# Graph attention on eight cores: adjacency stored in load order, and a running maximum in four stages

## The chip, the cores and the metric

The kernel runs on the 8 cores of one Trainium2 chip (trn2). Each core computes its own 1024 rows of the output, and no core waits for another. The metric is the device time of the slowest core, in microseconds (us). A profile shows one execution; its span reaches from a core's first instruction to its last.

## The reference, cut to what matters

x is 8192 x 128, adj is 8192 x 8192 (int32, few ones, the diagonal among them), W is 128 x 128.

```python
Wh = h @ W_w.T
si = Wh @ a1
sj = Wh @ a2
e = si[:, None] + sj[None, :]
e = jnp.where(e >= 0, e, NEG_SLOPE * e)          # NEG_SLOPE = 0.2
alpha = softmax(jnp.where(adj == 0, -1e9, e), axis=1)
agg = alpha @ Wh
elu = jnp.where(agg > 0, agg, jnp.expm1(agg))
out = layer_norm(h + elu, gamma, beta)
```

## The kernel before, in words

A core's 1024 rows are turned so that it needs a 1024-wide strip for each of the 8192 neighbours. The neighbours are cut into 64 tiles of 128. For tile t the adjacency strip is 128 partitions x 1024 int32 (512 KB), and the features are x tile t (128 x 128, kept with one more column for the sum of the weights).

**The factored softmax.** exp of the leaky score is written as a product: the neighbour's factor q scales its features (ScalarE, `scale_tile`, L473), and one weight per pair is max(P, g) times the mask. P depends on the row and on the running maximum, g on the neighbour. VectorE makes the weights of a tile in one instruction (`weights`, L618): the maximum of P (in PSUM) and g, and then an unsigned minimum with the bits of the adjacency entry. TensorE multiplies the weights by the scaled features and adds into PSUM (`product`, L302): 8 blocks of 128 rows for each tile, two MATMUL records for a block in fp32.

**Stages of the maximum.** The scores of all neighbours would be needed for one maximum, and the features come in over the first half of the run. So the maximum is a running one, in stages: tiles 0 to 15, 16 to 39, and 40 to 63 (`STAGES`, L37). Ahead of a stage, VectorE reduces the scores known so far (`part_max`), TensorE turns the column (`column_max`, L308), VectorE reduces again (`whole_max`, L582), makes the gaps (L587), the rises (L601, two halves) and the leaky terms and their drop (L605 to L613). ScalarE then makes g, q and the new P (L432, into the other PSUM buffer: p_two and p_one take turns) and, at the boundary, multiplies the eight accumulators by the shrink factor (`rescale`, L467). TensorE's first tile of the stage waits for that in four parts. `MAX_AT` says at which tile `part_max` stands; `whole_max` stands two tiles later on VectorE, and `column_max` one tile later on TensorE.

**The loads.** All are issued by SyncE's DMA queue, in one order written out by `loads_of` (L46): 16 groups of 4 x tiles (258 KB each, each one contiguous in HBM, 2064 bytes a partition), the adjacency of tiles 0 to 15 one tile at a time (512 KB, 4096 bytes a partition), tiles 16 to 51 in pairs (1 MB, 8192 bytes a partition), and tiles 52 to 63 in two spans, first columns 0 to 639 of each ("b", 320 KB), then columns 640 to 1023 of each ("c", 192 KB). `X_AT` sets where an x group stands: {t: n} puts group n ahead of the adjacency of tile t + 1, and its scores (`score`, L566, four tile scores of a group) ahead of tile t + 1 on VectorE.

In HBM the adjacency lies as `adj_t[NT // 2, P, 2, ROWS]`: for each pair of tiles and each partition, both tiles' rows side by side (8192 bytes). A pair load reads one unbroken 1 MB. A single-tile load reads 4096 bytes out of every 8192; a "b" or "c" piece reads 2560 or 1536 bytes out of every 8192.

adj_sb holds 20 tiles, the weights ring 12. A load of tile 20 or later waits until VectorE has used the tile that lay in its place. VectorE's tile t waits for its load and, from tile 12 on, for TensorE's tile t - 12. TensorE's tile t waits for VectorE's weights and ScalarE's scaled features.

**The end.** TensorE takes the b spans of tiles 52 to 57, then waits until VectorE has done all twelve b spans (`end_ready`), finishes blocks 0 to 4, then does the c spans. Blocks that are finished go through transpose, projection, ELU and layer norm in four parts, the first three beside the products.

Of the kernel before, what the change touches and what calls it, by code (L numbers as in the profile page):

```python
# [7 lines left out]
I32 = mybir.dt.int32  # L8
# [6 lines left out]
P = 128  # L15
N = 8192
D = 128
ROWS = N // CORES
NT = N // P
# [5 lines left out]
OWN = ROWS // P  # L25
# [3 lines left out]
BUFS = 20  # L29
# [3 lines left out]
SPANS = [(0, 5), (5, OWN)]  # L33
AHEAD = 4
FIRST_PAIR = 16

STAGES = [(0, 16), (16, 40), (40, NT)]  # L37

XB = 4
GROUPS = [(t, XB) for t in range(0, NT, XB)]  # L40
FIRST_GROUPS = STAGES[0][1] // XB
X_AT = {1: 4, 3: 5, 5: 6, 7: 7, 9: 8, 10: 9, 17: 10, 20: 11, 23: 12, 26: 13, 30: 14, 34: 15}
MAX_AT = {10: 1, 34: 2}


def loads_of():  # L46

    order = [f"x{n}" for n in range(FIRST_GROUPS)] + ["a0", "tail"]
    for t in range(1, FIRST_PAIR):
        if t - 1 in X_AT:  # L50
            order.append(f"x{X_AT[t - 1]}")
        order.append(f"a{t}")
    for t in range(FIRST_PAIR, NT - ENDS, 2):
        for before in (t - 1, t):
            if before in X_AT:
                order.append(f"x{X_AT[before]}")
        order.append(f"a{t}")
    for c in range(len(SPANS)):
        order += [f"{'bc'[c]}{t}" for t in range(NT - ENDS, NT)]
    return order  # L60


PARTS = [(0, 3), (3, 5), (5, 7), (7, 8)]


def stage_of(t):

    return next(s for s, (t0, t1) in enumerate(STAGES) if t < t1)


def part_of(b):

    return next(k for k, (b0, b1) in enumerate(PARTS) if b < b1)


def gat_kernel(nc, x_flat, adj_t, a_and_w, w_t_and_rows, out):

    ctx = ExitStack()
    with ctx:  # L79
        def sb(name, shape, dt=F32):  # L80
            return ctx.enter_context(nc.sbuf_tensor(name, shape, dt))

        def ps(name, shape):
            return ctx.enter_context(nc.psum_tensor(name, shape, F32))

        def sem(name):
            return ctx.enter_context(nc.semaphore(name))

        adj_sb = sb("adj_sb", [P, BUFS, ROWS], I32)
# [16 lines left out]
        g_cols = sb("g_cols", [P, NT])  # L106
        top = sb("top", [P, 2 * len(STAGES)])
        si_cols = sb("si_cols", [P, OWN])
        lift = sb("lift", [P, len(STAGES), OWN])
        leak = sb("leak", [P, len(STAGES), OWN])  # L110
        drop = sb("drop", [P, len(STAGES), OWN])
        shrink = sb("shrink", [P, len(STAGES), OWN])
# [9 lines left out]
        p_one = ps("p_one", [P, ROWS])  # L122
        p_two = ps("p_two", [P, ROWS])
# [7 lines left out]

        def max_ps_of(s):

            return (p_two, p_one, p_two)[s][:, 512:512 + P]


        turn_ps = [(p_one, p_one, p_two, p_one)[k][:, 0:512] for k in range(len(PARTS))]
        proj_ps = [(p_one, p_one, p_two, p_one)[k][:, 512:1024] for k in range(len(PARTS))]

        w_loaded = sem("w_loaded")  # L140
        x_loaded = [sem(f"x_loaded{n}") for n in range(len(GROUPS))]
# [4 lines left out]
        one_loaded = [sem(f'one_loaded{k}') for k in range(FIRST_PAIR)]  # L146
# [51 lines left out]
        def acc_of(b):  # L198

            k = part_of(b)  # L200
            n = b - PARTS[k][0]
            return acc[:, k, n * DB:(n + 1) * DB]

        def blocks_of(k, bank):

            count = PARTS[k][1] - PARTS[k][0]
            return bank[:, 0:count * D].rearrange("p (b k) -> p b k", k=D)
# [5 lines left out]
        def span(c):  # L213

            return slice(SPANS[c][0] * P, SPANS[c][1] * P)

        def end_sem(t, c):

            return (early_loaded, late_loaded)[c][t - (NT - ENDS)]
# [7 lines left out]
        @block.sync  # L227
        def _(sp):
            def load_x(n):
                first, count = GROUPS[n]  # L230
                rows = x_flat[first * P * DB:(first + count) * P * DB].rearrange("(p c) -> p c", p=P)
                sp.dma_start(x_sb[:, first:first + count, :].rearrange("p b k -> p (b k)"), rows).then_inc(  # L232
                    x_loaded[n], 16)

            def load_one(t):
                sp.dma_start(adj_sb[:, t, :], adj_t[t // 2, :, t % 2, :]).then_inc(one_loaded[t], 16)  # L236

            def load_adj(t):
                if t >= BUFS:

                    sp.wait_ge(e_ready, t + 1 - BUFS + 1)
                sp.dma_start(adj_sb[:, t % BUFS:t % BUFS + 2, :].rearrange("p a r -> p (a r)"),
                             adj_t[t // 2, :, :, :].rearrange("p a r -> p (a r)")).then_inc(
                    adj_loaded[t % BUFS // 2], 16)

            def load_end(t, c):

                if c == 0:

                    sp.wait_ge(e_ready, t - BUFS + 1)  # L250
                sp.dma_start(adj_sb[:, t % BUFS, span(c)], adj_t[t // 2, :, t % 2, span(c)]).then_inc(end_sem(t, c), 16)

            def load_tail():
                sp.dma_start(wgb_sb[:, :], w_t_and_rows).then_inc(tail_loaded, 16)  # L254

            def store(k):
                b0, b1 = PARTS[k]

                sp.wait_ge(out_ready, b1)
                rows = out[b0 * P:b1 * P, :].rearrange("(b p) k -> p b k", p=P)  # L260
                sp.dma_start(rows, work[:, b0:b1, :]).then_inc(out_stored, 16)

            sp.dma_start(aw_sb[:, :], a_and_w).then_inc(w_loaded, 16)
            for load in loads_of():
                if load == "tail":
                    load_tail()
                elif load[0] == "x":
                    load_x(int(load[1:]))
                elif load[0] in "bc":
                    load_end(int(load[1:]), "bc".index(load[0]))  # L270
                elif int(load[1:]) < FIRST_PAIR:
                    load_one(int(load[1:]))
                else:
                    load_adj(int(load[1:]))
            for k in range(len(PARTS)):
                store(k)

            sp.wait_ge(out_stored, 16 * len(PARTS))

        @block.tensor  # L280
        def _(pe):
# [23 lines left out]
            def column_max(s):  # L305

                pe.wait_ge(top_part, s + 1)
                nc.tensor.matmul(max_ps_of(s), top[:, 2 * s:2 * s + 1].broadcast_to([P, P]), ident[:, :],  # L308
                                 start=True, stop=True).then_inc(max_done, 1)
# [77 lines left out]
            for t in range(NT - ENDS):  # L387
                if t - 1 in MAX_AT:
                    column_max(MAX_AT[t - 1])
                if t == 2:  # L390
# [32 lines left out]
        def _(act):  # L423
# [11 lines left out]
            def factors(s):  # L435
                t0, t1 = STAGES[s]

                act.wait_ge(gap_ready, s + 1)
                nc.scalar.activation(g_cols[:, t0:t1], gap[:, t0:t1], ACT.Exp,  # L439
                                     scale=1.0 - SLOPE).then_inc(g_ready, 1)  # L440
                nc.scalar.activation(q_cols[:, t0:t1], gap[:, t0:t1], ACT.Exp, scale=SLOPE).then_inc(q_ready, 1)
# [74 lines left out]
            act.wait_ge(rows_wide, 1)  # L516
            nc.scalar.copy(wide_sb[:, :, :].rearrange("p n k -> p (n k)"), wide_ps).then_inc(rows_ready, 1)
            act.wait_ge(rows_ready, 1)
            for s in (1, 2):
                t0, t1 = STAGES[s]  # L520
                factors(s)
                p_half(s, 0)
                p_half(s, 1)
                join(s)
                for t in range(t0, t0 + AHEAD):
                    scale_tile(t)
                rescale(s)
                for t in range(t0 + AHEAD, t1):
                    scale_tile(t)
# [18 lines left out]
        def _(dve):  # L548
# [21 lines left out]
            def part_max(s):  # L570
                t1 = STAGES[s][1]

                dve.wait_ge(scored, t1 // XB)
                nc.vector.reduce_max(top[:, 2 * s:2 * s + 1], s_cols[:, 0:t1], AX_X).then_inc(top_part, 1)
# [146 lines left out]
            for t in range(1, NT - ENDS):  # L721
                if t - 1 in X_AT:
                    score(X_AT[t - 1])
                if t - 1 in MAX_AT:
                    part_max(MAX_AT[t - 1])
                if t == 4:
                    leaky(0)
                if t - 3 in MAX_AT:
                    s = MAX_AT[t - 3]
                    whole_max(s)  # L730
# [51 lines left out]
def build_program(nc):  # L782

    def given(name, shape, dt=F32):
        return nc.dram_tensor(name, shape, dt, kind="ExternalInput").ap()

    x_flat = given("x_flat", [NT * P * DB])
    adj_t = given("adj_t", [NT // 2, P, 2, ROWS], I32)
    a_and_w = given("a_and_w", [D, 2 + D])
    w_t_and_rows = given("w_t_and_rows", [D, D + 2])  # L790
    out = nc.dram_tensor("out", [ROWS, D], F32, kind="ExternalOutput").ap()
    gat_kernel(nc, x_flat, adj_t, a_and_w, w_t_and_rows, out)


# [29 lines left out]
```

## Time and profile before

| What | us |
|---|---|
| Median of 3 runs | 154.75 (154.08 to 156.09) |
| The profiled execution's own time | 153.75 |
| Span of its slowest core | 151.9 (all cores 150.9 to 151.9) |
| PE busy, DVE busy, ACT busy | 132.7, 113.9, 39.1 |
| HBM read | 37.91 MB, 253 GB/s over the span |

Engines: PE is TensorE, DVE is VectorE, ACT is ScalarE, SP is SyncE with its queue SPq. L302 is line 302 of the kernel. The page's table above is of one of two cores with a span of 151.9; the rows below are of the other one, core 2. "Idle before, releaser" is the time that an engine waited ahead of an instruction, and what ended it. GB/s is what the core's DMA engines moved in a stretch. The time of the whole execution is 1.85 us longer than the span.

### The profile page before, as it was taken

To read this page: it belongs to the slowest core of one execution; us is meant where nothing else is said; L and a number is where in the kernel's file an instruction comes from. 1 tells how busy PE (TensorE), PEld (TensorE's weight loads), DVE (VectorE), ACT (ScalarE), POOL (GpSimd) and SP (SyncE) were. 2 spreads that over 40 slices of the span, in tenths; PEclk is the share of its full clock that TensorE was granted. 3 is DMA by queue.
4 is the path that set the end of the run, shared out by engine and by line. 5 is a ranking of instruction groups with operands and counts; after the bars stand their busy time and mean duration, and the time that the engine had idled before them with its cause. 6 is when DMAs were issued, how large, how long until landed. Compare 5 with 4: busy or idle time off the path is not lost.

```text
span 151.9 us, 2917 instructions; the slowest of 8 cores (150.9 to 151.9 us)
## 1 busy us (share of the span) xinstructions
PE 132.7 (87%) x1106; PEld 125.6 (83%) x1106; DVE 113.9 (75%) x296; ACT 39.1 (26%) x127; POOL 4.1 (3%) x12
## 2 busy tenths in 40 slices
PE   4969999949569987999999999999999999989800
PEld 2637898939469987999999999999999999979700
DVE  0598888677388865987886999987996997068283
ACT  3018900000017892000000025892000000270430
POOL 2000000000000000000000000000000000003011
PEclk9999999999999999999999999999999999999985
DMA  5889999999999999999999999999999940001101
GB/s 112 189 198 337 371 309 239 291 356 232 284 395 357 317 289 308 335 344 345 329 344 342 330 347 356 334 308 282 331 341 281 315 170 13 0 0 53 37 0 52
DMA packets 12046, 38.63 MB, mean 254 GB/s; under 512 B 1280, under 2 KB 4096, under 8 KB 9728
## 3 DMA queue, kind: packets, MB, share of 16 engines
q1 hardware_dynamic: 12032, 38.44, 79.9%
q8 instruction: 9, 0.15, 0.4%
q14 instruction: 5, 0.04, 0.1%
HBM read 37.91 MB, written 0.52 MB: 253 GB/s over the span
## 4 chain that ended last, share of the span: by engine, by line
PE 53%; DMA 30%; SPq 7%; DVE 3%; ACT 2%; issue 2%; POOL 0%; POOLq 0%; DVEq 0%
PE acc L302 52%; DMA adj_sb<-adj_t 30%; SPq L236 4%; SPq L232 3%; DVE wgt L618 1%; ACT work L495 1%; PE p_one L368 1%; ACT agg L501 1%; POOL rstd L768 0%; PE p_one L356 0%; POOLq L79 0%; PE p_two L368 0%; SPq L254 0%; DVE agg L665 0%; DVE stats L673 0%
## 5 line engine op out<-in xcount | busy, mean ns | idle before, releaser
L302 PE MATMUL acc<-x_sb,wgt 128*128 128x129 f32 x896 | 103.4, 276 | 6.2 <-DVE wgt L618 6.2
L302 PEld LDWEIGHTS acc<-x_sb,wgt 128*128 128x128 f32 x896 | 101.3, 192 | 7.8 <-DVE wgt L618 7.5
L618 DVE SCALAR_TENSOR_TENSOR wgt<-p_two,g_cols,adj_sb 128x1024 f32<-128x1024 f32 (+3 forms) x53 | 51.9, 1018 | 11.4 <-DMA adj_sb<-adj_t 10.8
L618 DVE SCALAR_TENSOR_TENSOR wgt<-p_one,g_cols,adj_sb 128x1024 f32<-128x1024 f32 x24 | 30.0, 1280 | 8.2 <-DMA adj_sb<-adj_t 7.0
L473 ACT ACTIVATE x_sb<-x_sb,q_cols 128x128 f32<-128x128 f32 x56 | 17.0, 418 | 0.1
L302 PE MATMUL acc<-own_scaled,wgt 128*128 128x129 f32 x128 | 15.6, 279 | 0.8 <-DVE wgt L618 0.6
L302 PEld LDWEIGHTS acc<-own_scaled,wgt 128*128 128x128 f32 x128 | 14.7, 192 | 1.9 <-DVE wgt L618 1.4
L439 ACT ACTIVATE g_cols<-gap 128x24 f32<-128x24 f32 (+1 forms) x3 | 0.6, 216 | 55.6 <-DVE gap L587 55.6
L566 DVE CUSTOM_DVE_ANT_0 junk<-x_sb,work 128x128 f32<-128x128 f32 x64 | 14.5, 287 | 0.3 <-DMA x_sb<-x_flat 0.3
L480 ACT COPY sums<-acc 128x258 f32<-128x258 f32 (+2 forms) x4 | 1.5, 376 | 31.9 <-PE acc L302 31.9
L290 PE MATMUL acc<-zeros 128*128 128x387 bf16 x24 | 6.6, 419 | 1.9 <-POOL zeros L776 1.9
L768 POOL TENSOR_TENSOR rstd<-var_eps,minus_half 128x2 f32<-128x2 f32 (+2 forms) x4 | 3.0, 739 | 144.7 <-DVE var_eps L684 144.7
L656 DVE SCALAR_TENSOR_TENSOR work<-work,x_sb 128x256 f32<-128x256 f32 (+2 forms) x4 | 1.7, 423 | 6.5 <-ACT work L495 6.5
L554 DVE CUSTOM_DVE_ANT_0 junk<-x_sb,work 128x128 f32<-128x128 f32 x8 | 1.9, 289 | 5.7 <-ACT work L505 5.7
L290 PEld LDWEIGHTS acc<-zeros 128*128 128x128 bf16 x24 | 2.8, 119 | 3.7 <-POOL zeros L776 1.9
L566 DVE DVE_READ_ACCUMULATOR2_ANT s_cols<- 128x1 f32 x64 | 5.3, 83 | 0.0
L467 ACT ACTIVATE acc<-acc,shrink 128x129 f32<-128x129 f32 x16 | 4.3, 359 | 2.1 <-PE acc L302 2.1
L432 ACT ACTIVATE p_two<-agg 128x512 f32<-128x512 f32 x4 | 2.4, 598 | 5.3 <-DVE agg L601 5.3
L297 PEld LDWEIGHTS p_one<-ident,si_cols 128*128 128x128 f32 x16 | 2.2, 212 | 1.3 <-DVE si_cols L554 1.3
L700 DVE SCALAR_TENSOR_TENSOR work<-work,rstd,wide_sb 128x128 f32<-128x128 f32 x8 | 2.5, 348 | 0.9 <-POOL rstd L768 0.8
L297 PE MATMUL p_one<-ident,si_cols 128*128 128x128 f32 x16 | 2.6, 307 | 0.2
L368 PE MATMUL p_one<-wgb_sb,num_t 128*128 128x128 f32 x12 | 2.0, 292 | 0.7 <-ACT num_t L487 0.7
(58 smaller groups left out, 45.3 us busy)
## 6 DMA issues: line engine op xcount, KB each, us to landing
adj_sb<-adj_t SPq DMA_DIRECT2D x18, 1024.0 KB, 26.8
adj_sb<-adj_t SPq DMA_DIRECT2D x16, 512.0 KB, 17.0
x_sb<-x_flat SPq DMA_DIRECT2D x16, 258.0 KB, 17.3
adj_sb<-adj_t SPq DMA_DIRECT2D x12, 320.0 KB, 20.7
adj_sb<-adj_t SPq DMA_DIRECT2D x12, 192.0 KB, 10.9
out<-work SPq DMA_DIRECT2D x2, 128.0 KB, 2.0
out<-work SPq DMA_DIRECT2D x1, 192.0 KB, 3.3
aw_sb<-a_and_w SPq DMA_DIRECT2D x1, 65.0 KB, 1.9
```

The lines of the kernel that those rows point to most:

```text
L232: sp.dma_start(x_sb[:, first:first + count, :].rearrange("p b k -> p (b k)"), rows).then_inc(x_loaded[n], 16)
L236: sp.dma_start(adj_sb[:, t, :], adj_t[t // 2, :, t % 2, :]).then_inc(one_loaded[t], 16)
L290: nc.tensor.matmul(acc[:, n % BANKS, 0:3 * DB], zeros[:, 0:P], zeros[:, :], start=True, stop=True, skip_group_check=True)
L297: mm = nc.tensor.matmul(p_one[:, b * P:(b + 1) * P], si_cols[:, b:b + 1].broadcast_to([P, P]), ident[:, :], start=True, stop=True)
L302: return nc.tensor.matmul(acc_of(b), wgt[:, t % SLOTS, b * P:(b + 1) * P], table_of(t), start=False, stop=t == NT - 1, skip_group_check=True)
L368: mm = nc.tensor.matmul(blocks_of(k, proj_ps[k])[:, b - b0, :], num_t[:, b, :], wt_sb[:, :], start=True, stop=True)
L467: nc.scalar.activation(acc_of(b), acc_of(b), ACT.Copy, scale=shrink[:, s, b:b + 1]).then_inc(rescaled, 1)
L473: nc.scalar.activation(table_of(t)[:, 0:D], x_sb[:, t, 0:D], ACT.Copy, scale=q_cols[:, t:t + 1]).then_inc(scaled, 1)
L566: ins = nc.vector.tensor_tensor_reduce(junk[:, n % 2, k, :], x_sb[:, t, 0:D], v2_row, 1.0, 0.0, ALU.mult, ALU.add, s_cols[:, t:t + 1])
L618: return nc.vector.scalar_tensor_tensor(out=wgt[:, t % SLOTS, part], in0=(p_two, p_one)[s % 2][:, part], scalar=g_cols[:, t:t + 1], in1=ad ...
L700: nc.vector.scalar_tensor_tensor(out=work[:, b, :], in0=work[:, b, :], scalar=rstd[:, b:b + 1], in1=beta_sb[:, :], op0=ALU.mult, op1=ALU.a ...
L768: nc.gpsimd.tensor_tensor(rstd[:, b0:b1], var_eps[:, b0:b1], minus_half[:, b0:b1], ALU.pow).then_inc(rstd_ready, 1)
```

## The change

The adjacency becomes one flat array in which the pieces lie in the order of their loads. Each load, be it a single tile, a pair or a b or c piece, reads one unbroken stretch. Its shape in SBUF, its number of bytes and its rows per partition stay the same.

The stages become four: 0 to 15, 16 to 31, 32 to 47, and 48 to 63. `MAX_AT` puts their maxima at tiles 10, 26 and 42. As a stage needs only the scores up to its last tile, the x groups are spread further: groups 4 to 7 stand ahead of tiles 2, 5, 8 and 11 (before, groups 4 to 9 stood ahead of tiles 2, 4, 6, 8, 10 and 11), and the last group stands ahead of tile 42's pair (before: 34's). p_one and p_two change places in the tail, because the last stage's P is now in p_one.

```diff
-STAGES = [(0, 16), (16, 40), (40, NT)]
+STAGES = [(0, 16), (16, 32), (32, 48), (48, NT)]
-X_AT = {1: 4, 3: 5, 5: 6, 7: 7, 9: 8, 10: 9, 17: 10, 20: 11, 23: 12, 26: 13, 30: 14, 34: 15}
-MAX_AT = {10: 1, 34: 2}
+X_AT = {1: 4, 4: 5, 7: 6, 10: 7, 16: 8, 19: 9, 22: 10, 26: 11, 32: 12, 35: 13, 38: 14, 42: 15}
+MAX_AT = {10: 1, 26: 2, 42: 3}
...
+def pieces_of():
+
+    pieces, first = {}, 0
+    for load in loads_of():
+        if load[0] not in "abc":
+            continue
+        t = int(load[1:])
+        c0, c1 = (0, OWN) if load[0] == "a" else SPANS["bc".index(load[0])]
+        count = 2 if load[0] == "a" and t >= FIRST_PAIR else 1
+        pieces[load] = (first, t, count, c0 * P, c1 * P)
+        first += P * count * (c1 - c0) * P
+    return pieces
...
-            return (p_two, p_one, p_two)[s][:, 512:512 + P]
+            return (p_two, p_one, p_two, p_one)[s][:, 512:512 + P]
-        turn_ps = [(p_one, p_one, p_two, p_one)[k][:, 0:512] for k in range(len(PARTS))]
-        proj_ps = [(p_one, p_one, p_two, p_one)[k][:, 512:1024] for k in range(len(PARTS))]
+        turn_ps = [(p_two, p_two, p_one, p_two)[k][:, 0:512] for k in range(len(PARTS))]
+        proj_ps = [(p_two, p_two, p_one, p_two)[k][:, 512:1024] for k in range(len(PARTS))]
...
+            pieces = pieces_of()
+
+            def piece(load):
+                first, t, count, c0, c1 = pieces[load]
+                return adj_flat[first:first + P * count * (c1 - c0)].rearrange("(p c) -> p c", p=P)
...
-                sp.dma_start(adj_sb[:, t, :], adj_t[t // 2, :, t % 2, :]).then_inc(one_loaded[t], 16)
+                sp.dma_start(adj_sb[:, t, :], piece(f"a{t}")).then_inc(one_loaded[t], 16)
...
-                             adj_t[t // 2, :, :, :].rearrange("p a r -> p (a r)")).then_inc(
+                             piece(f"a{t}")).then_inc(
...
-                sp.dma_start(adj_sb[:, t % BUFS, span(c)], adj_t[t // 2, :, t % 2, span(c)]).then_inc(end_sem(t, c), 16)
+                sp.dma_start(adj_sb[:, t % BUFS, span(c)], piece(f"{'bc'[c]}{t}")).then_inc(end_sem(t, c), 16)
...
-            for s in (1, 2):
+            for s in range(1, len(STAGES)):
```

## Rows read from the trace of the kernel before

**Rows 1.** Waits by engine, core 2: who waited for whom, us in total, times, longest.

```profile
PE acc L302 <- DVE wgt L618: 7.1, 8, 2.2
...
DVE wgt L618 <- DMA adj_sb<-adj_t: 19.6, 19, 2.3
```

**Rows 2.** Timeline of PE, core 2: start, us, instruction, count, idle before and releaser.

```profile
13.88 2.02 PE L302 MATMUL acc<-own_scaled,wgt 128*128 128x129 f32 x16
...
41.31 2.05 PE L302 MATMUL acc<-x_sb,wgt 128*128 128x129 f32 x16 [2.20 <-DVE wgt L618]
44.18 11.24 PE L302 MATMUL acc<-x_sb,wgt 128*128 128x129 f32 x96 [0.82 <-DVE wgt L618]
56.13 31.36 PE L302 MATMUL acc<-x_sb,wgt 128*128 128x129 f32 x272 [0.71 <-DVE wgt L618]
87.33 0.39 PE L308 MATMUL p_two<-ident,top 128*128 128x128 f32 x2
87.55 42.37 PE L302 MATMUL acc<-x_sb,wgt 128*128 128x129 f32 x376
```

**Rows 3.** Chain that ended last, core 2, in order of time: start, us, what.

```profile
30.02 24.68 DMA adj_sb<-adj_t
...
54.80 1.29 DVE wgt L618
...
56.13 31.36 PE acc L302 x272
```

**Rows 4.** Stretches, core 2: busy us and counts by engine, PE clock, DMA share, GB/s.

```profile
8.00:40.00 32.00, 26.16 (x208) 23.25 (x206) 24.36 (x97) 7.64 (x25) 0.00 (x0) 1.00 0.99 283
...
34.00:40.00 6.00, 5.11 (x46) 4.92 (x45) 3.65 (x20) 0.00 (x0) 0.00 (x0) 1.00 0.98 233
40.00:48.00 8.00, 5.87 (x50) 5.68 (x51) 6.34 (x10) 1.13 (x4) 0.00 (x0) 1.00 1.01 365
48.00:64.00 16.00, 15.29 (x131) 14.63 (x130) 12.70 (x27) 9.92 (x35) 0.00 (x0) 1.00 0.99 314
64.00:96.00 32.00, 32.00 (x287) 31.83 (x286) 27.75 (x60) 3.44 (x12) 0.00 (x0) 1.00 1.00 342
104.00:112.00 8.00, 8.00 (x74) 8.00 (x73) 6.71 (x7) 0.00 (x0) 0.00 (x0) 1.00 0.95 320
```

**Rows 5.** DMA traffic, core 2: packets by size, cumulative; issues, KB, us to landing.

```profile
DMA packets 12046, 38.63 MB, mean 254 GB/s; under 512 B 1280, under 2 KB 4096, under 8 KB 9728
...
adj_sb<-adj_t SPq DMA_DIRECT2D x16, 512.0 KB, 18.0
x_sb<-x_flat SPq DMA_DIRECT2D x16, 258.0 KB, 18.5
```

**Rows 6.** Timeline of DVE, core 2: tiles 18 to 23.

```profile
54.80 2.48 DVE L618 SCALAR_TENSOR_TENSOR wgt<-p_one,g_cols,adj_sb 128x1024 f32<-128x1024 f32 x2 [1.71 <-DMA adj_sb<-adj_t]
58.59 1.28 DVE L618 SCALAR_TENSOR_TENSOR wgt<-p_one,g_cols,adj_sb 128x1024 f32<-128x1024 f32 x1 [1.32 <-DMA adj_sb<-adj_t]
60.63 3.70 DVE L618 SCALAR_TENSOR_TENSOR wgt<-p_one,g_cols,adj_sb 128x1024 f32<-128x1024 f32 x3
```

**Rows 7.** Timeline of DVE, core 2, around the third stage and at the end.

```profile
88.06 0.28 DVE L582 TENSOR_REDUCE top<-p_two 128x1 f32<-128x128 f32 x1
...
92.25 1.28 DVE L618 SCALAR_TENSOR_TENSOR wgt<-p_one,g_cols,adj_sb 128x1024 f32<-128x1024 f32 x1
93.46 4.85 DVE L618 SCALAR_TENSOR_TENSOR wgt<-p_two,g_cols,adj_sb 128x1024 f32<-128x1024 f32 x4
...
121.22 8.05 DVE L618 SCALAR_TENSOR_TENSOR wgt<-p_two,g_cols,adj_sb 128x640 f32<-128x640 f32 x14 [1.05 <-DMA adj_sb<-adj_t]
```

**Rows 8.** Timeline of ACT, core 2: the third stage's factors, P and rescaling.

```profile
88.65 0.22 ACT L439 ACTIVATE g_cols<-gap 128x24 f32<-128x24 f32 x1 [30.05 <-DVE gap L587]
...
95.63 2.15 ACT L467 ACTIVATE acc<-acc,shrink 128x129 f32<-128x129 f32 x8 [1.65 <-PE acc L302]
```

More of the change, by code:

```diff
@@ L73, in part_of, with gat_kernel @@
     return next(k for k, (b0, b1) in enumerate(PARTS) if b < b1)
-def gat_kernel(nc, x_flat, adj_t, a_and_w, w_t_and_rows, out):
+def gat_kernel(nc, x_flat, adj_flat, a_and_w, w_t_and_rows, out):
     ctx = ExitStack()
@@ L787, in build_program @@
     x_flat = given("x_flat", [NT * P * DB])
-    adj_t = given("adj_t", [NT // 2, P, 2, ROWS], I32)
+    adj_flat = given("adj_flat", [NT * P * ROWS], I32)
     a_and_w = given("a_and_w", [D, 2 + D])
@@ L791, in build_program @@
     out = nc.dram_tensor("out", [ROWS, D], F32, kind="ExternalOutput").ap()
-    gat_kernel(nc, x_flat, adj_t, a_and_w, w_t_and_rows, out)
+    gat_kernel(nc, x_flat, adj_flat, a_and_w, w_t_and_rows, out)
 def kernel(x, adj, L0_gnn_W_w, L0_gnn_a1, L0_gnn_a2, L0_gnn_gamma, L0_gnn_beta):
@@ L818 @@
         rows = np.concatenate([rows[:, first:], rows[:, :first]], axis=1)
-        adj_t = rows.reshape(ROWS, NT // 2, 2, P).transpose(1, 3, 2, 0)
-        maps.append({"x_flat": x_flat, "adj_t": np.ascontiguousarray(adj_t), **shared})
+        adj_t = rows.reshape(ROWS, NT, P).transpose(2, 1, 0)
+        adj_flat = np.concatenate([adj_t[:, t:t + n, c0:c1].reshape(-1) for _, t, n, c0, c1 in pieces_of().values()])
+        maps.append({"x_flat": x_flat, "adj_flat": adj_flat, **shared})
     results = run_bass_kernel_spmd(nc, maps, core_ids=list(range(CORES))).results
```

## The prediction, as it was put on record

> **What bounds the kernel now.** I began with the waits by engine. TensorE waited 8 times for VectorE's weights, 7.1 us in all, and VectorE waited 19 times for an adjacency load, 19.6 us in all [rows 1]. So the chain behind TensorE's idle time is load, weights, product. The timeline of TensorE then tells where: its first product starts at 13.88, its last wait of that kind ends at 56.13, where 272 and then 376 records follow without a break [rows 2]. The 272 records are 17 tiles of 16 records, up to the column maximum at 87.33 that stands ahead of tile 35, so the wait at 56.13 is the one ahead of tile 18. The chain of waits says the same from the other end: a transfer of adjacency up to 54.70, one weight instruction, and TensorE from 56.13 [rows 3]. From there TensorE sets the pace, with 31.36/17 = 1.84 us a tile.
>
> Had TensorE run at 1.84 us from its first product, tile 18 would have started at 13.88 + 18 x 1.84 = 47.0. So at most 56.13 - 47.0 = 9.1 us can be won from the loads, and all of it lies ahead of tile 18. Whatever the change does to loads after that counts only if it makes them late.
>
> The last view is the table of stretches [rows 4]. The DMA share is 0.95 to 1.01 in each: the DMA engines never idle, SyncE's queue keeps them fed. But what they move differs: 283 GB/s from 8 to 40, with 233 from 34 to 40, then 365 from 40 to 48, 314 from 48 to 64, and 342 from 64 to 96. Single tiles (4096 bytes out of every 8192) fill the stretch up to 40, as the bytes in load order show: 11.2 MB lie ahead of the first pair, and 283 x 32 us = 9.06 MB come in from 8 to 40 alone.
>
> **Part 1, fewer feature bytes ahead of a tile.** By the diff, x groups 8 and 9 leave the first sixteen tiles. Counting the load order, tile 18's pair has 7 x groups beyond the first four ahead of it before and 5 after; tile 22's pair has 8 and 7. A group is 258 KB = 0.264 MB. Two groups at 283 GB/s [rows 4] are 1.87 us, so tile 18's pair lands that much earlier. But the next late load is close: VectorE ends tile 22 at about 60.63 + 2 x 1.23 = 63.1 [rows 6], and TensorE wants it at 56.13 + 4 x 1.84 = 63.5, a margin of 0.4 us. Tile 22 itself comes one group earlier, 0.264 MB at 314 GB/s = 0.84 us. So part 1 alone moves TensorE by 0.4 + 0.84 = 1.2 us, not by 1.87: tile 22 becomes the tile that is waited for. The scores that move with the groups (four instructions each) move into stretches in which VectorE is busy 12.70 of 16 and 27.75 of 32 us [rows 4]; behind them wait only weights that are tiles ahead.
>
> **Part 2, unbroken stretches.** Instructions, bytes and rows are as before; only the place in HBM changes, so the price is a rate. The bounds come from rows 4 and are applied to the 9.06 MB of the stretch from 8 to 40. Worst: 233 GB/s, the worst stretch in the trace, 38.9 us instead of 32, a loss of 6.9. Best: 342 GB/s, the long stretch of pairs, 26.5 us, a gain of 5.5. No change: 0. The nearest stretch with only unbroken pieces, large and small, is 48 to 64, pairs and x groups together, at 314 GB/s: 28.9 us, a gain of 3.1.
>
> Against taking all of that stands the stretch from 104 to 112, where the pieces are broken too (2560 bytes out of every 8192) and come at 320 GB/s [rows 4]: so the breaks alone don't make a load slow. And an x group, which is unbroken, and half as large, takes 18.5 us from issue to landing beside 18.0 us of a single tile [rows 5]. For it stand 233 GB/s on single tiles and 365 GB/s just behind them, where pairs begin. I take half of 3.1, **1.6 us**.
>
> A rule of the Trainium skill speaks against this part: DMA: Bandwidth & Descriptors (Rules for kernel authors) says that the shape of the tile in SBUF decides the descriptors, one for each partition's row, at build time. By that rule an unbroken source would leave every descriptor as it is, and the sum would be that of part 1 alone. The trace agrees with one packet per row: 9472 rows of loads, 256 rows of the two small tables, 1024 rows of output and 1280 small packets are 12032 of the 12046 [rows 5]. The same page (Latency and other measured facts) lists slow reads at power-of-two row pitches of 512 KiB and more, and says to lay tiles out contiguously; a pitch of 8 KB is far below its list, and 320 GB/s at that pitch fits that it isn't slow there.
>
> The tail of the load stream has to come forward as well. From 87.55 TensorE does 17 tiles of 16 records and 6 b spans of 10, 332 records at 42.37/376 = 0.113 us, and then needs all twelve b spans, at 125.0 [rows 2]. VectorE starts the last two of them at 121.22, behind a wait for their load, and ends them at about 122.9 [rows 7]: 2.1 us to spare. A gain up to 2.1 us needs no faster tail; beyond that the whole stream must have become shorter, which part 2 does if it does anything.
>
> **Part 3, a fourth stage.** On TensorE: one more column maximum, 87.55 - 87.33 = 0.22 us [rows 2]. On ScalarE: factors, P and eight rescalings, 2.15 us of these [rows 8], on an engine that is busy 3.44 of 32 us. TensorE's stretch that holds the old third boundary runs at 42.37/376 = 0.113 us a record and the one without at 31.36/272 = 0.115 [rows 2], so the rescaling there cost nothing that can be seen. Bounds for a new one: 0 and the whole 2.15; I take 0.1. VectorE's part: from `whole_max` at 88.06 to the first weights of the new stage at 93.46 are 5.4 us, of which about three weights (3.6 us) are work that it does anyway [rows 7]. TensorE takes 5 tiles, 9.2 us, from the column maximum to the boundary, so the first weights of the new stage are ready with some 2 us to spare; were VectorE to reach tile 45 far ahead, it would stop there until TensorE is at tile 43, and still have that spare time. Sum: **0.3 us** lost. That the boundary of 40 moves to 32 costs nothing new, since the boundary's own time is the same, and tiles 26 to 32 lie behind the last wait. Swapping the two PSUM buffers in the tail has one answer: none, the last stage's P is then in the other one.
>
> **The sum**, against the profiled execution's own 153.75 (1.0 below the median of the runs shown): 1.2 + 1.6 - 0.3 = 2.5 us off, 151.25 in that count, and from the median 154.75 - 2.5 = **152.2 us**.
>
> **The rivals.**
>
> - *Layout does nothing.* The rate from 8 to 40 stays at 283, part 1 and part 3 remain: 154.75 - 1.2 + 0.3 = **153.9**. For it: one packet per row and the broken b pieces at 320. Against: 233 next to 365.
> - *Layout gives the pairs' rate.* 342 from the first tiles on: 5.5 + 1.2 - 0.3 = 6.4, less what TensorE then meets at tiles 20 to 26, where each pair mostly has an x group ahead: 1.31 MB at 342 is 3.8 us against TensorE's 3.7, near nothing a pair, about 1 us in all: 154.75 - 5.4 = **149.3**. For it: 365 GB/s directly behind the singles, with x groups among the loads. Against: nothing in the trace shows small pieces that fast for long.
> - *The dense stretches meet each other (slower).* All cores read their singles in step, now from half the address span at a time. If that brings the rate from 8 to 40 down to 250, between 233 and 283, this takes 36.2 us, 4.2 more: 154.75 + 4.2 - 1.2 + 0.3 = **158.1**. It decides from 283 GB/s down; below 275 it has eaten the 0.9 us of parts 1 and 3, and below 252 the kernel is 2% slower. For it: rates do fall to 233 with every DMA engine busy. Against: the pairs are unbroken and have the best long stretch.
> - *The new stage stalls.* If TensorE waits out the whole rescaling at tile 48, 2.15 us, the forecast becomes 152.2 + 2.1 = **154.3**. Against it, the boundary at 40 shows no such wait.
>
> **How the numbers follow.** Forecast (rate between 288 and 308, time 151.2 to 153.4): 0.37, time 152.2. Layout does nothing: 0.25. Layout at the pairs' rate, from 148 to 151.2: 0.26. Denser reads collide: 0.08. The stage stalls: 0.04. A measurement of this kernel can tell about 2%, that is 3.1 us: faster means below 151.65, slower above 157.85. Faster takes the pairs' case and about a third of the forecast's: 0.38. Slower takes most of the colliding case: 0.06. Within 2%: 0.56. The range of 148.6 to 155.0 leaves out the colliding case, some of the stalls, and the best end of the pairs' case; the forecast's own range is 151.2 to 153.4.
>
> **What would show it.** Part 1: TensorE's last wait for weights should be ahead of tile 20 to 26, no longer 18, and its first sixteen tiles should be done 1 to 2 us earlier. Part 2: the rate from 8 to 40 should be near 298, and the weakest six microseconds in it should be well above 233; if it is 283 the second number of the sum is wrong, if it is 330 or more the pairs' case is right. Part 3: two rescalings at tiles 32 and 48, TensorE's records at 0.113 to 0.115 us through both; a wait for ScalarE there would make it wrong. If TensorE shows waits for weights after tile 52, the tail of the loads has become the bound, and the gain is cut at about 2 us.

## The result, and the profile after

The changed kernel takes 147.46 us (median of 4 runs, 146.83 to 147.63); the kernel before took 154.62 in the runs beside it. The ratio is 0.9515, with a 95% interval of 0.9443 to 0.9587: **faster by 4.85%**, 7.2 us. The forecast was 152.2 with a range of 148.6 to 155.0, so the measured time lies below the range, 1.8 us beyond the rival *layout gives the pairs' rate*. The profiled execution took 146.83 with a span of 145.0; that is 6.9 us less span, and what lies around it is as before (1.8). Executions in which a part of the chip ran slow are left out of all ratios, but the profiled ones of *layout only* and *ends unbroken* below were of that kind (one core's span is 2 to 3 us above the others'), so their rates and spreads are weaker evidence than the rest.

The waits by engine, core 5 (the slowest), say where the 6.9 us come from. Columns: who waited for whom, us in total, times, longest.

```profile
DVE wgt L638 <- DMA adj_sb<-adj_flat: 13.2, 16, 2.0
...
PE acc L322 <- DVE wgt L638: 0.4, 2, 0.2
PE acc L322 <- ACT acc L487: 0.4, 1, 0.4
```

TensorE's 7.1 us of waiting for weights [rows 1] have become 0.4. VectorE still waits 13.2 us for loads, but now far enough ahead of TensorE that almost none of it comes through. One wait is new: 0.4 us for a rescaling.

The stretches of core 5, with the columns of rows 4:

```profile
8.00:40.00 32.00, 30.20 (x256) 28.24 (x255) 29.31 (x92) 9.34 (x31) 0.00 (x0) 1.00 1.01 335
...
34.00:40.00 6.00, 6.00 (x57) 6.00 (x56) 5.58 (x11) 1.70 (x6) 0.00 (x0) 1.00 1.03 340
40.00:48.00 8.00, 7.60 (x66) 7.23 (x65) 6.00 (x13) 6.53 (x24) 0.00 (x0) 1.00 0.99 321
48.00:64.00 16.00, 15.71 (x135) 15.15 (x135) 11.58 (x31) 0.46 (x2) 0.00 (x0) 1.00 1.01 327
64.00:96.00 32.00, 32.00 (x285) 31.67 (x284) 28.57 (x66) 9.01 (x32) 0.00 (x0) 1.00 0.99 337
...
104.00:112.00 8.00, 8.00 (x72) 8.00 (x73) 7.48 (x10) 4.61 (x17) 0.00 (x0) 1.00 0.99 319
```

Beside [rows 4]: the first stretch goes from 283 to 335 GB/s, and the hole of 233 from 34 to 40 is gone (340). So is the burst of 365 behind it. The pairs' long stretch from 64 to 96 is nearly the same (342, now 337), and so are the eight microseconds from 104 to 112, with end pieces that were broken (320) and are unbroken now (319). The experiments show that these eight are too short to judge the end pieces by.

TensorE's timeline, core 5:

```profile
13.87 2.02 PE L322 MATMUL acc<-own_scaled,wgt 128*128 128x129 f32 x16
...
44.23 19.02 PE L322 MATMUL acc<-x_sb,wgt 128*128 128x129 f32 x160 [0.40 <-ACT acc L487]
63.48 2.05 PE L322 MATMUL acc<-x_sb,wgt 128*128 128x129 f32 x16 [0.22 <-DVE wgt L638]
65.37 0.39 PE L328 MATMUL p_two<-ident,top 128*128 128x128 f32 x2
65.75 29.07 PE L322 MATMUL acc<-x_sb,wgt 128*128 128x129 f32 x256
94.66 0.39 PE L328 MATMUL p_one<-ident,top 128*128 128x128 f32 x2
94.88 28.08 PE L322 MATMUL acc<-x_sb,wgt 128*128 128x129 f32 x248
```

Counting 16 records a tile, tile 16 starts at 44.23 and tile 18 at 44.23 + 32 x 19.02/160 = 48.0, against 56.13 [rows 2]: 8.1 of the 9.1 us that the loads could give. Of these, 1.2 are lost again behind it: the 160 records from 44.23 on take 0.119 us each, where the 272 of before took 0.115 from 56.13 on, one wait of 0.2 us follows, and there is one more column maximum. The last wait for weights is ahead of tile 26.

The mean rate is only half of what changed. Each load leaves sixteen completion records, one from each DMA engine, and VectorE's wait ends with the last. For the pair of tile 18 they read in the two traces:

```
us from the span's start      first   middle   last
before (core 2)               46.05   48.86    54.70
after  (core 5)               42.38   43.58    45.31
```

The middle engine is 5.3 us earlier, the last one 9.4 us. The 54.70 is the landing that ended the chain [rows 3]. **The spread between the middle and the last engine went from 5.8 to 1.7 us**, and no mean rate shows that. It isn't a matter of these two cores: as a mean over the 8 cores, this pair's middle completion comes 4.4 us earlier (48.3, now 43.9) and its last 8.2 us (53.5, now 45.3).

### The profile page after: what moved, and what is told of

The parts are those of the page before. It is cut to its first block, busy times and chain, and to the rows that moved or that the text cites. A ratio compares the mean times of both kernels' runs of the same rounds, so it can differ in the third digit from the quotient of the medians.

```text
span 145.0 us, 2947 instructions; the slowest of 8 cores (144.1 to 145.0 us)
## 1 busy us (share of the span) xinstructions
PE 131.0 (90%) x1108; PEld 125.2 (86%) x1108; DVE 115.2 (79%) x304; ACT 42.8 (30%) x141; POOL 4.1 (3%) x12
## 2 busy tenths in 40 slices
DMA packets 12046, 38.63 MB, mean 266 GB/s; under 512 B 1280, under 2 KB 4096, under 8 KB 9728
## 4 chain that ended last, share of the span: by engine, by line
PE 49%; DMA 31%; SPq 8%; DVE 5%; issue 3%; ACT 2%; POOL 1%; POOLq 0%; DVEq 0%
PE acc L322 47%; DMA adj_sb<-adj_flat 31%; SPq L256 4%; SPq L246 3%; DVE wgt L638 2%; ACT work L515 1%; PE p_two L388 1%; ACT agg L521 1%; DVE junk L586 1%; POOL rstd L788 1%; PE p_two L376 0%; POOLq L93 0%; PE p_one L388 0%; SPq L274 0%; DVE agg L685 0%
## 5 line engine op out<-in xcount | busy, mean ns | idle before, releaser
L638 DVE SCALAR_TENSOR_TENSOR wgt<-p_one,g_cols,adj_sb 128x1024 f32<-128x1024 f32 (+2 forms) x44 | 41.3, 987 | 8.5 <-DMA adj_sb<-adj_flat 8.4
L638 DVE SCALAR_TENSOR_TENSOR wgt<-p_two,g_cols,adj_sb 128x1024 f32<-128x1024 f32 (+1 forms) x33 | 40.5, 1247 | 5.2 <-DMA adj_sb<-adj_flat 4.7
L459 ACT ACTIVATE g_cols<-gap 128x16 f32<-128x16 f32 x4 | 0.8, 211 | 51.5 <-DVE gap L607 51.5
L322 PEld LDWEIGHTS acc<-own_scaled,wgt 128*128 128x128 f32 x128 | 14.5, 192 | 0.9 <-ACT own_scaled L493 0.5
L322 PE MATMUL acc<-own_scaled,wgt 128*128 128x129 f32 x128 | 15.0, 276 | 0.3 <-DVE wgt L638 0.2
L586 DVE CUSTOM_DVE_ANT_0 junk<-x_sb,work 128x128 f32<-128x128 f32 x64 | 14.5, 284 | 0.0
L487 ACT ACTIVATE acc<-acc,shrink 128x129 f32<-128x129 f32 x24 | 6.4, 357 | 4.7 <-PE acc L322 4.7
L310 PE MATMUL acc<-zeros 128*128 128x387 bf16 x24 | 6.1, 393 | 1.9 <-POOL zeros L796 1.9
L452 ACT ACTIVATE p_one<-agg 128x512 f32<-128x512 f32 x4 | 2.4, 601 | 4.9 <-DVE agg L621 4.9
L621 DVE TENSOR_SCALAR agg<-si_sb,top 128x512 f32<-128x512 f32 x7 | 3.4, 479 | 0.0
## 6 DMA issues: line engine op xcount, KB each, us to landing
adj_sb<-adj_flat SPq DMA_DIRECT2D x16, 512.0 KB, 14.5
x_sb<-x_flat SPq DMA_DIRECT2D x16, 258.0 KB, 16.6
```

Source lines behind the costliest of these rows:

```text
L310: nc.tensor.matmul(acc[:, n % BANKS, 0:3 * DB], zeros[:, 0:P], zeros[:, :], start=True, stop=True, skip_group_check=True)
L322: return nc.tensor.matmul(acc_of(b), wgt[:, t % SLOTS, b * P:(b + 1) * P], table_of(t), start=False, stop=t == NT - 1, skip_group_check=True)
L452: nc.scalar.activation((p_two, p_one)[s % 2][:, halves(h)], rise[:, halves(h)], ACT.Exp, scale=SLOPE - 1.0).then_inc(p_ready, 1)
L487: nc.scalar.activation(acc_of(b), acc_of(b), ACT.Copy, scale=shrink[:, s, b:b + 1]).then_inc(rescaled, 1)
L586: ins = nc.vector.tensor_tensor_reduce(junk[:, n % 2, k, :], x_sb[:, t, 0:D], v2_row, 1.0, 0.0, ALU.mult, ALU.add, s_cols[:, t:t + 1])
L621: nc.vector.tensor_scalar(rise[:, halves(h)], si, top_of(s), 0.0, ALU.add, ALU.max).then_inc(rise_ready, 1)
```

## The experiments

For every kernel the rate of the first stretch (8 to 40 us) and of the pairs' stretch (48 to 96 us) is the mean over the 8 cores, and the spread is that between the middle and the last of a load's sixteen completions, as a mean over the loads whose middle completion lies from 16 to 46 us, and from 50 to 96 us, and over the 8 cores. They are worked out from the traces. Each ratio is to the kernel before as it ran beside that kernel (medians from 154.62 to 155.59), so kernels are compared with each other by their ratios.

| Kernel | us (median) | ratio, 95% interval | GB/s, 8 to 40 | GB/s, 48 to 96 | spread, 16 to 46 | spread, 50 to 96 |
|---|---|---|---|---|---|---|
| before | 154.62 | 1 | 290 | 334 | 3.2 | 5.1 |
| after | 147.46 | 0.9515 [0.9443, 0.9587] | 332 | 335 | 1.6 | 1.6 |
| layout only | 149.27 | 0.9608 [0.9537, 0.9679] | 330 | 335 | 1.6 | 2.2 |
| order only | 153.77 | 0.9907 [0.9875, 0.994] | 284 | 334 | 2.9 | 4.0 |
| singles unbroken | 149.12 | 0.9639 [0.9557, 0.9721] | 330 | 334 | 1.9 | 2.4 |
| ends unbroken | 154.71 | 0.9965 [0.9933, 0.9996] | 286 | 333 | 2.9 | 5.6 |
| pitch 4352 | 149.69 | 0.9642 [0.9567, 0.9717] | 324 | 332 | 1.6 | 2.0 |
| pitch 8448 | 151.11 | 0.9733 [0.9637, 0.9829] | 310 | 336 | 2.4 | 2.9 |
| pitch 12288 | 148.97 | 0.9605 [0.9552, 0.9659] | 330 | 336 | 1.5 | 1.9 |
| pitch 16384 | 155.62 | 0.9999 [0.9977, 1.0022] | 284 | 331 | 2.7 | 4.6 |
| pitch 8192, first half only | 159.32 | 1.0262 [1.0146, 1.0377] | 277 | 333 | 3.5 | 6.5 |
| pairs as halves | 153.94 | 0.9921 [0.9886, 0.9956] | 322 | 319 | 1.5 | 2.8 |
| pairs as unbroken singles | 148.78 | 0.9593 [0.9542, 0.9644] | 331 | 325 | 1.5 | 1.5 |
| four stages, early x | 150.36 | 0.9699 [0.9658, 0.9739] | 330 | 335 | 1.8 | 2.1 |

**Which half of the change?** Storage alone, order alone, and the storage of either kind of broken piece alone.

Layout only:

```diff
-STAGES = [(0, 16), (16, 32), (32, 48), (48, NT)]      # and X_AT, MAX_AT, the PSUM buffers
+STAGES = [(0, 16), (16, 40), (40, NT)]                # as before; adj_flat stays
```

> The changed kernel with the three stages and the load order of before: only the storage of the adjacency changes. Theory A (the rate of the single-tile loads is the whole matter): the rate from 8 to 40 us is 320 to 340 GB/s as in the changed kernel, and the time 148 to 149.5. Theory B (the order and the fewer feature bytes carry the gain): the rate is up, but the time stays above 151.

149.27 us and 330 GB/s: theory A. Order only, on the kernel before:

```diff
-STAGES = [(0, 16), (16, 40), (40, NT)]                # and X_AT, MAX_AT, the PSUM buffers
+STAGES = [(0, 16), (16, 32), (32, 48), (48, NT)]      # as after; adj_t stays
```

> The kernel before with the four stages and the load order of after, the adjacency stored as before. Theory A: the rate from 8 to 40 us stays at 275 to 295 GB/s, the time is 153 to 154.5. Theory B: 151 or less.

153.77 us at 284 GB/s: theory A again, and part 1 less part 3 of the prediction (1.2 - 0.3 = 0.9 us) held within what can be measured (1.4, with an interval of 0.9 to 1.9). Core 5's trace has the same hole as before, and its last wait for weights stands where part 1 had put it, ahead of tile 22 (80 records ahead of the column maximum of tile 27):

```profile
34.00:40.00 6.00, 4.98 (x44) 4.79 (x43) 3.44 (x11) 0.00 (x0) 0.00 (x0) 1.00 0.98 239
...
62.93 9.46 PE L302 MATMUL acc<-x_sb,wgt 128*128 128x129 f32 x80 [1.01 <-DVE wgt L618]
```

Singles unbroken, and ends unbroken, each on the kernel before:

```diff
-sp.dma_start(adj_sb[:, t, :], adj_t[t // 2, :, t % 2, :]).then_inc(one_loaded[t], 16)
+sp.dma_start(adj_sb[:, t, :], adj_more[t, :, :]).then_inc(one_loaded[t], 16)        # [16, P, ROWS]
```

> The kernel before, only the sixteen single tiles read from an array in which each is unbroken; pairs and end pieces as before. Theory A: all of the layout's gain is in these, so within 0.7 us of the layout-only kernel (148 to 149.5), rate from 8 to 40 us 320 to 340 GB/s. Theory C (the end pieces matter too): at least 1.5 us slower than the layout-only kernel.

```diff
-sp.dma_start(adj_sb[:, t % BUFS, span(c)], adj_t[t // 2, :, t % 2, span(c)])
+sp.dma_start(adj_sb[:, t % BUFS, span(c)], end_piece(t, c))                         # unbroken
```

> The kernel before, only the end pieces (b and c of tiles 52 to 63) read from an array in which each is unbroken. Theory A: 154 to 155, no change, and the rate from 104 to 112 us stays at 310 to 330 GB/s. Theory C: 153 or less, with a rate there above 335.

149.12 and 154.71: all of the layout's gain that can be measured is in the sixteen single tiles, 8.4 of the 33.6 MB of adjacency. What they do shows at tile 18's pair again. As a mean over the cores, unbroken singles alone bring its middle completion from 48.3 to 46.0 and its last from 53.5 to 48.0: 5.5 us at the last one, nearly all of the 5.6 by which the kernel is faster (0.9639), and 2.3 at the middle one.

The end pieces gain 1 us of time at most (0.9965, interval from 0.9933), as TensorE doesn't wait for their loads in the kernel before. But their rate does depend on the storage; the stretch from 104 to 112 hides it. From the middle completion of the last pair to that of the last b piece, as a mean over the cores, the eight kernels that read these pieces broken move 275 to 297 GB/s (the kernel before 295), and the five that read them unbroken 311 to 319 (*ends unbroken* 319; *pairs as halves* is left out, as its last pair comes late). A stretch that holds the b pieces, before on core 2 and after on core 5:

```profile
100.00:118.00 18.00, 18.00 (x163) 18.00 (x163) 15.38 (x16) 3.61 (x13) 0.00 (x0) 1.00 0.97 305
```

```profile
100.00:118.00 18.00, 18.00 (x162) 17.86 (x161) 16.50 (x20) 6.64 (x25) 0.00 (x0) 1.00 0.99 314
```

**What is slow in the singles?** The next five kernels are the kernel before with only the place of the single tiles in HBM changed. The bytes, the rows of 4096 bytes, the instructions and the order stay.

```diff
-adj_t[t // 2, :, t % 2, :]
+adj_more[t, :, 0:ROWS]                               # [16, P, ROWS + 64]: pitch 4352
+adj_more[t // 2, :, t % 2 * ROWS:(t % 2 + 1) * ROWS] # [8, P, 2 * ROWS + 64]: pitch 8448
+adj_more[t // 4, :, t % 4, :]                        # [4, P, 4, ROWS]: pitch 16384
+adj_more[t, :, 0, :]                                 # [16, P, 2, ROWS]: pitch 8192, first half only
+adj_more[t // 3, :, t % 3, :]                        # [6, P, 3, ROWS]: pitch 12288
```

> The kernel before, its sixteen single tiles read from an array with 4352 bytes a partition of which 4096 are read: broken by 256 bytes after every row. Theory D (a load must be unbroken): the rate from 8 to 40 us is 270 to 295 GB/s and the time 153.5 to 155.5, as before. Theory P (what is slow is the pitch of 8192 bytes, a power of two): 320 to 340 GB/s and 148.5 to 150.5.

> The kernel before, its single tiles two side by side as before, but with 256 bytes of padding behind each partition's two rows: 4096 read out of every 8448. Theory P: 320 to 340 GB/s from 8 to 40 us, 148.5 to 150.5. Theory D, and theory H (only half of the span is read at a time, whatever the pitch): 270 to 295 GB/s, 153.5 to 155.5.

> The kernel before, its single tiles stored four side by side: 4096 bytes read out of every 16384. Theories P and H: worse than before, 200 to 265 GB/s from 8 to 40 us and 156 to 162. Theory D (broken is broken): 270 to 295 GB/s and 153.5 to 155.5.

> The kernel before, its single tiles each in a megabyte of its own, 4096 bytes read out of every 8192, and always the first half of them; no second tile ever reads the other half. If two neighbouring tiles that share a region disturb each other, 320 GB/s or more from 8 to 40 us and about 149.5. If the pitch or the breaks do it (P, H, D): 295 GB/s at most; under H, with one half only for all sixteen tiles, below before's 283, perhaps 240, and 156 to 160.

The first stretch of each, in that order, each on the slowest core of its own run. Pitch 4352:

```profile
8.00:40.00 32.00, 29.58 (x245) 27.24 (x244) 29.36 (x103) 8.49 (x28) 0.00 (x0) 1.00 1.00 322
```

Pitch 8448:

```profile
8.00:40.00 32.00, 27.41 (x224) 24.88 (x222) 26.63 (x99) 7.64 (x25) 0.00 (x0) 1.00 1.00 315
```

Pitch 16384:

```profile
8.00:40.00 32.00, 26.08 (x208) 23.25 (x206) 24.63 (x97) 7.64 (x25) 0.00 (x0) 1.00 0.99 279
```

First half only:

```profile
8.00:40.00 32.00, 24.38 (x180) 21.65 (x179) 21.70 (x84) 7.55 (x25) 0.00 (x0) 0.95 0.99 273
```

Theory D fell with the first: a load broken behind every row by 256 bytes is nearly as fast as an unbroken one (149.69, interval overlapping that of the unbroken singles). Theory P held there and missed twice: 256 bytes on top of 8192 gave 310 GB/s, about half of the gain in rate, and 16384 was no worse than 8192. Theory H expected the first-half kernel to be the slowest, which it is (159.32), though at 277 GB/s instead of 240; but it expected at most 295 GB/s for 8448, and 16384 to be worse. What these misses leave is a narrower H, made after them: a load is slow when all its rows start in the same half of 8192 bytes. On a pitch of 8192 or of 16384 all 128 rows of a load start in the same half, on 8448 they drift from one half to the other, on 4096 and 12288 they take turns. The 12288 puts it to the test against a theory G of the gaps, because its gaps are the widest but one:

> The kernel before, its sixteen single tiles stored three side by side: 4096 bytes read out of every 12288, so that successive rows fall into the first and the second half of 8192 in turn. Theory H (what is slow is that a load's rows all fall into the same half of 8192): 310 GB/s or more from 8 to 40 us and 149 to 151.5, although the gaps are wider than before's. Theory G (the wider the gap, the slower): 275 to 290 GB/s and 155 to 157.

```profile
8.00:40.00 32.00, 30.18 (x248) 27.56 (x246) 29.10 (x103) 8.55 (x28) 0.00 (x0) 1.00 1.00 330
```

330 GB/s and 148.97 us, as fast as unbroken. Theory H, not G: 4096 bytes read out of 12288 are full speed, 4096 out of 8192 are not. This doesn't part H from a theory P that counts only powers of two from 8192 up, as that one expects 12288 to be fast too; what speaks against it is that 8448 is no power of two and got only half of the gain. The b pieces fit H, being slow on the pitch of 8192. The c pieces (1536 bytes of each 8192, all in the same half) don't: between the last b and the last c piece the same eight kernels move 331 GB/s as a mean, the five 334. Why the half should matter isn't shown by any run here.

**Is it only the start of a run?** The changed kernel, with each pair loaded in two pieces, once as halves of the old storage and once as unbroken singles:

```diff
-sp.dma_start(adj_sb[:, t % BUFS:t % BUFS + 2, :]..., piece(f"a{t}")).then_inc(adj_loaded[...], 16)
+for k in range(2):
+    sp.dma_start(adj_sb[:, t % BUFS + k, :], adj_more[t // 2, :, k, :]).then_inc(adj_loaded[...], 16)  # halves
+    sp.dma_start(adj_sb[:, t % BUFS + k, :], adj_more[t + k, :, :]).then_inc(adj_loaded[...], 16)      # or unbroken
```

> The changed kernel, its eighteen pairs each loaded as two single tiles from the storage of before (4096 bytes out of every 8192); the first sixteen tiles and the end pieces stay unbroken. Theory S (such reads are slow wherever they stand): 275 to 300 GB/s from 48 to 96 us against 337, TensorE waits for weights behind tile 20 again, 151 to 156. Theory E (only the first stretch of a run suffers from them): 320 GB/s or more and 147 to 148.5.

> The changed kernel, its eighteen pairs each loaded as two single tiles, each unbroken (4096 bytes a row, one half-megabyte stretch). The control of the run with halves: if the smaller rows or the doubled number of loads cost, the rate from 48 to 96 us falls below 325 GB/s; theories S and E both expect 325 to 340 and 147 to 148.5.

The halves, core 4, the stretch from 34 us, where the loads of pairs begin to move, to 96, and behind it, of the waits by engine, TensorE's for weights:

```profile
34.00:96.00 62.00, 57.38 (x485) 54.93 (x484) 45.94 (x101) 17.38 (x60) 0.00 (x0) 1.00 1.00 315
```

```profile
PE acc L321 <- DVE wgt L637: 5.5, 7, 1.4
```

The unbroken singles, core 1, the same two:

```profile
34.00:96.00 62.00, 60.67 (x528) 59.38 (x527) 50.42 (x114) 17.38 (x60) 0.00 (x0) 1.00 0.99 322
```

```profile
PE acc L321 <- DVE wgt L637: 2.3, 4, 0.9
```

Theory S was right in the time (153.94 against 148.78, and 5.5 us of waits), and wrong in the rate that it gave for it: 319 GB/s as a mean over the cores, where it expected 300 at most, against 325 in the control. The loads of pairs move from about 34 us on, though, and from 34 to 96 the means are 314 and 324 GB/s: 10 GB/s over 62 us are 0.63 MB, 1.9 of the 5.2 us. The rest isn't in the mean rate. VectorE waits for the last completion of both pieces, and these come later than the rate says. The spread within a piece is 2.8 us against 1.5, and the second piece of a pair falls behind as a whole: as a mean over the cores, tile 36 has its middle completion 0.7 us and its last 2.5 us later than in the control, tile 37 4.4 and 5.8. So halves slow a run in the pairs' stretch too, and **they do it more by how late the last completion comes than by the mean rate**. Why the second piece falls behind isn't shown. The control took 1.3 us more than the changed kernel, with intervals that overlap; its smaller rows cost some rate (325 GB/s against 335), and whether they cost time stays open.

**Order and stages under the new storage.** The changed kernel with the old `X_AT`:

```diff
-X_AT = {1: 4, 4: 5, 7: 6, 10: 7, 16: 8, 19: 9, 22: 10, 26: 11, 32: 12, 35: 13, 38: 14, 42: 15}
+X_AT = {1: 4, 3: 5, 5: 6, 7: 7, 9: 8, 10: 9, 17: 10, 20: 11, 23: 12, 26: 13, 30: 14, 34: 15}
```

> The changed kernel with the x groups in the order of before (groups 8 and 9 ahead of tiles 10 and 11, and so on), the four stages and the storage as changed. If the later x groups are what separates the layout alone (149.3) from the changed kernel (147.5): 149 to 149.8, with a wait for weights of 2 us or more ahead of tile 20, and the fourth stage costs 0.3 us at most. If the shorter stages gain by themselves: 148 or less.

150.36, more than either expectation allowed, and 2.9 us above the changed kernel, so with four stages in place the later x groups are worth more than the 1.2 us of the sum. The wait is not where it was expected; the largest on core 6 is 1.0 us, ahead of tile 26:

```profile
66.20 2.05 PE L322 MATMUL acc<-x_sb,wgt 128*128 128x129 f32 x16 [1.00 <-DVE wgt L638]
```

Against the layout alone (three stages, the same x order, 149.27), the four stages are 1.1 us slower, with intervals that overlap (0.9608 [0.9537, 0.9679] and 0.9699 [0.9658, 0.9739]). So a cost of the fourth stage between nothing and about 2.7 us stays open. Order and stages together gain 0.9 percent under the new storage (0.9608 to 0.9515, intervals that overlap), as much as under the old one (0.9907).

## Why the prediction was wrong, by its own steps

- **What bounds the kernel** held: the chain load, weights, product, with 9.1 us to be won ahead of tile 18. There 8.1 were won, of which 6.9 reached the end.
- **Part 1 less part 3** held as a sum (order only: 1.4 us where 0.9 was said), and the wait moved to tile 22, as said. With part 2 it simply adds: 3.9 percent from the layout alone and 0.9 from the order alone are the 4.85 measured for both.
- **Part 2 is the step that failed, by size.** Its term was 1.6 us, and the layout alone gave 3.9 percent, about 6 us. It took half of 3.1 us, 298 GB/s, and 332 were measured over the cores (290 before). Priced with the prediction's own bytes, 9.06 MB at 332 are 27.3 us, 4.7 off 32. Two rows had talked the price down. The b pieces (320 GB/s from 104 to 112, also broken on a pitch of 8192) were read as proof that breaks alone don't make a load slow. That was a reading of too short a stretch: over all the b pieces the kernel before moves 295 GB/s, and the same pieces unbroken 319. And the x group's 18.5 us to landing beside the single's 18.0 [rows 5] only showed that both stood in the same queue: after the change both fell, to 16.6 and 14.5.
- **A term was missing.** The sum priced loads by the mean rate of sixteen engines, while VectorE waits for the last. For tile 18's pair the spread behind the middle was 5.8 us and became 1.7: 4.1 us that no term of the sum held. That fits the miss of the rival with the pairs' rate: it took 342 GB/s, more than the 332 measured, and still came out too slow at 149.3.
- **The rules beside the sum.** One packet per row stayed true, as the packet count is the same after (12046), and yet the rate rose from 290 to 332 GB/s: the number of packets didn't decide it. The rule of the Trainium skill that the tile's shape in SBUF fixes the descriptors at build time (DMA: Bandwidth & Descriptors, Rules for kernel authors) agrees with that count; what failed is the step from it to an unchanged time. The other rule bore on the case: the Trainium skill, DMA: Bandwidth & Descriptors (Latency and other measured facts), says of copies between HBM tensors on a pitch of 4 MiB that 4 KiB more restores the full rate while 192 bytes more don't. The prediction set it aside because a pitch of 8 KB is small. The runs show the same remedy at 8 KB: 4 KiB more (12288) gave all of it, 256 bytes more (8448) about half.
- **Part 3**: TensorE's records keep their pace over the new boundaries, 29.07/256 = 0.1136 and 28.08/248 = 0.1132 us, and a column maximum takes 0.2 to 0.4. The only wait for a rescaling on core 5 is 0.4 us, at tile 16, a boundary that was there before. Whether the 0.3 us of the sum is right isn't shown, as the fourth stage's cost is open up to 2.7 us.
- **The tail** had been given 2.1 us to spare unless the stream got shorter. It did. On core 0 there is a wait just there now, before the last 44 records ahead of the first transpose, so the next gain on TensorE would meet the end pieces:

```profile
117.53 5.18 PE L322 MATMUL acc<-x_sb,wgt 128*128 128x129 f32 x44 [0.38 <-DVE wgt L638]
```

- *Denser reads collide* and *the new stage stalls* fell: denser reads came faster (330 GB/s unbroken), and no wait at 32 or 48 was seen.

## What to carry to other kernels

When consecutive rows of a load stand on a power-of-two pitch and fill only part of it, try another pitch: for 4096-byte rows on 8192, a third tile side by side (12288) did as much here as storing every load unbroken, without changing an instruction. Price a load by its last DMA engine and not by the mean rate: look at the completions of a late load, first, middle and last, and put the spread into the sum. A term that comes out of "there it doesn't matter" is only as good as the stretch that it is read from, and this one (320 GB/s in eight microseconds, 295 over all the pieces) was too short; where two rows of a trace pull in opposite directions (233 and 320 GB/s here), the range has to reach both.

## What the runs showed of the hardware that was not expected

- Single tiles of 4096-byte rows on eight cores at once, with some x groups between them (8 to 40 us): 290 GB/s a core on a pitch of 8192, 284 on 16384, 277 when always in the first half of 8192, 310 on 8448, 324 on 4352, 330 on 4096 and on 12288.
- A spread that has opened stays open: after slow singles (3.2 us) it is 5.1 us in the fast pairs' stretch (6.5 after the first-half singles), with 334 GB/s as the mean; after fast singles it is 1.5 to 2.4. Which engine is the last one was not read.
- End pieces of 2560-byte rows on the same pitch of 8192 are slower broken (275 to 297 GB/s) than unbroken (311 to 319), those of 1536-byte rows hardly (331 and 334). What parts the two was not tried.
